# Merging the relation finish with the relational tables, moving root products, and rebuilding MLP and score stages of a graph kernel

### What is the reference?

```python
# layer 1: MLP on the node and the sum of its edge attributes
agg = segment_sum(edge_attr, dst)
h = silu(concatenate([x, agg], -1) @ W1 + b1) @ W2 + b2
x = layernorm(x + (x + layer_norm(h, gamma, beta)))
# layer 2: a score for each edge and relation (16), softmax, sums by relation
...
x = layernorm(x + node_part)            # node_part is x times a factor of the node
# layer 3: two relational convolutions (4 relations)
for W, root, bias in ((W1, root1, b1), (W2, root2, b2)):
    m = where(edge_type == r, x_src @ W[r]) * edge_weight
    h = segment_sum(m, dst) + h_in @ root + bias     # relu after the first
x = layernorm(x + h)
```

### What was edited?

The relation finish, its norm and the first table become one stage: the norm runs by groups, and a window's transpose and products start when its group is done. Root products leave the tables and stand at the head of the sums, read from the transposed features that the tables keep. The last rows are stored by groups. The MLP's norm uses `bn_stats` and `bn_aggr`, with the mean taken out of W2 and b2 ahead. In the score stage the queues of VectorE and ScalarE are unrolled, 32 of the 44 chunks pick nine tiles instead of eight, and 400 tiles are gathered instead of 432.

```diff
 def aggregate(acc, fill, scale, ring, roots):                 # the sums
     tensor:
+        pe.wait_ge(root_in.sem, root_in.at(16 * 2))
+        for n in range(NW):
+            if n >= BANKS:
+                pe.wait_ge(root_added.sem, root_added.at(1 + n - BANKS + 1))
+            pe.matmul(root_place(n), xt_all[:, n * P:(n + 1) * P], w_root[:, :], start=True, stop=True).then_inc(root_made.sem, 1)
     vector:
+        dve.tensor_copy(acc_w, bias) / dve.tensor_tensor(acc_w, residual, bias, ALU.add)
+        for n in range(NW):
+            dve.wait_ge(root_made.sem, root_made.at(n + 1))
+            dve.tensor_tensor(acc_w[:, n, :], acc_w[:, n, :], root_place(n), ALU.add).then_inc(root_added.sem, 1)
...
+def norm_factors(dve, link, y3, stats, mean_var, factor, measured, rooted, n):
+    for w in range(G):
+        last = dve.bn_stats(stats[:, w * 6:(w + 1) * 6], y3[:, w, :])
+    link(last)
+    for w in range(G):
+        last = dve.bn_aggr(mean_var[:, 2 * w:2 * w + 2], stats[:, w * 6:(w + 1) * 6])
+    link(last)
+    dve.sem_inc(measured.sem, 1)
+    dve.wait_ge(rooted.sem, rooted.at(n))
+    link(dve.reciprocal(factor[:, :], factor[:, :]))
...
 def layer_norm(x, y, rows_out=None):
+    for g in range(NG):
+        lo, hi = g * G, min((g + 1) * G, full)
+        sp.wait_ge(normed.sem, normed.at(g + 1))
+        sp.dma_start(rows_out[lo * P:hi * P, :].rearrange("(w p) c -> p w c", p=P), x3[:, lo:hi, :]).then_inc(stored.sem, 16)
...
 def mlp_layer(x):
     gpsimd:
-        pool.tensor_tensor(grouped(base), xg[:, 0:GD]..., by_window(beta_b), ALU.add).then_inc(based.sem, 1)
+        pool.tensor_tensor(base2[:, k, :], xg[:, 0:GD], xg[:, 0:GD], ALU.add).then_inc(doubled.sem, 1)
+        pool.tensor_tensor(both, both, by_window(beta_b), ALU.add).then_inc(based.sem, 1)
     vector:
-        norm_group(...); link(y * gamma_b); y + base; link(y + x); norm_group(...)
+        norm_factors(dve, link, y3, stats, mean_var, factor, measured, rooted, g * 2 + 1)
+        for w in range(G):
+            last = dve.scalar_tensor_tensor(y3[:, w, :], y3[:, w, :], factor[:, w:w + 1], gamma_b[:, :], ALU.mult, ALU.mult)
+        dve.tensor_tensor(y[:, :], y[:, :], base2[:, g % 2, :], ALU.add).then_inc(normed.sem, 1)
+        norm_factors(dve, link, y3, stats, mean_var, factor, measured, rooted, g * 2 + 2)
+        for w in range(G):
+            last = dve.tensor_scalar(to[:, w, :], y3[:, w, :], mean_var[:, 2 * w:2 * w + 1], factor[:, w:w + 1], ALU.subtract, ALU.mult)
...
 def relation_scores(...):
-    CT = 24
-    U = 8
-    FETCHED = TILES - U * NCH
+    CT = 40
+    U_MORE, U, PAIRS_MORE = 9, 8, 16
+    picks_of = lambda c: U_MORE if c < 2 * PAIRS_MORE else U
+    FETCHED = TILES - PICKS
     vector:
-        dve.sem_inc(issuing.sem, 1)            # beside each wait of a pick, twice
-    with dve.Fori(0, NPAIR - 1) as i:
-        for k in range(2):
-            score_chunk(i * 2 + k, k, i, True)
+    for c in range(NCH):
+        score_chunk(c, c % 2, c // 2, c < NCH - 1)
...
-def relation_finish(x, acc, rel_b, xnm):
-def rgcn_project(x, src, layer, acc, src4_tiles, place_of, ewn_e):
+def rgcn_tables(src, xt_all, layer, relations=None):
     AT_ONCE, PLACES, TURN = 4, 4, 4
     tensor:
+        def turn_x(t):
+            if relations:
+                pe.wait_ge(finished.sem, finished.at(last_group(t) + 1))
+            ... four transposes straight from src to ps_x ...
+        for n in range(NW):
+            if n % TURN == 0:
+                pe.wait_ge(xt_ready.sem, xt_ready.at(n // TURN + 1))
+                if n // TURN + 1 < TURNS:
+                    turn_x(n // TURN + 1)
+            if n >= PLACES:
+                pe.wait_ge(evacuated.sem, evacuated.at(n - PLACES + 1))
+            pe.matmul(place_in(n), xt_all[:, n * P:(n + 1) * P], w_all[:, :], start=True, stop=True).then_inc(made.sem, 1)
     scalar:
+        if relations:
+            act_e.activation(rel[:, :], rel[:, :], ACT.Exp).then_inc(exp_ready.sem, 1)
+            roots(2)
+        put_x(0)
+        for n in range(NW):
+            if n % TURN == 0 and n // TURN + 1 < TURNS:
+                roots(last_group(n // TURN + 1) + 2)
+                put_x(n // TURN + 1)
+            act_e.wait_ge(made.sem, made.at(n + 1))
+            act_e.copy(y4[:, h, at, :], place_in(n)).then_inc(evacuated.sem, 1)
     vector, first table only: the relation finish as before, then
+        for g in range(NG):
+            link(dve.tensor_tensor(y3, grouped_at(src, g), top[:, ws].unsqueeze(2).to_broadcast([P, G, D]), ALU.mult))
+            norm_factors(dve, link, y3, stats, mean_var, factor, measured, rooted, g + 1)
+            for w in range(G):
+                last = dve.tensor_scalar(to[:, w, :], y3[:, w, :], mean_var[:, 2 * w:2 * w + 1], factor[:, w:w + 1], ALU.subtract, ALU.mult)
+            link(last)
+            dve.sem_inc(finished.sem, 1)
```

More of the change, by code:

```diff
@@ L1417, in aggregate @@
                 ring_rows, pairs_in, stepped, place_of = ring
+                residual, xt_all, w_root, b_b, root_in = roots
+                root_made, root_added = signal("np_made"), signal("np_added")
+                root_place = lambda n: ps_s[:, n % BANKS * 512:n % BANKS * 512 + D]
                 with nc.Block() as block:
@@ L1547, in norm_scratch, with layer_norm @@
                     sb(stack, "ln_eps", [P, 1]))
[L1549 to L1562, removed]
+        def norm_factors(dve, link, y3, stats, mean_var, factor, measured, rooted, n):
[8 more added lines that the diff above has]
+            link(dve.reciprocal(factor[:, :], factor[:, :]))
+        def layer_norm(x, y, rows_out=None):
             done = ExitStack()
@@ L1712, in _ @@
                         dve.wait_ge(loaded.sem, 16 * 8)
-                        with dve.Fori(0, NG) as g:
+                        prep = chain(dve, prepared)
+                        prep(dve.memset(eps[:, :], EPS))
+                        w2_3 = w2[:, :].rearrange("p (k c) -> p k c", k=2)
+                        prep(dve.tensor_reduce(w2_mean[:, :], w2_3, AX.X, ALU.add))
+                        prep(dve.scalar_tensor_tensor(w2_3, w2_mean[:, :].unsqueeze(2).to_broadcast([P, 2, D]), -1.0 / D, w2_3,
+                                                      ALU.mult, ALU.add))
@@ L1714, in _ @@
+                        prep(dve.tensor_reduce(b2_mean[:, :], b2_b[:, :], AX.X, ALU.add))
+                        prep(dve.scalar_tensor_tensor(b2_b[:, :], b2_mean[:, :].to_broadcast([P, D]), -1.0 / D, b2_b[:, :],
+                                                      ALU.mult, ALU.add))
+                        assert prep.count[0] == PREPARED
+                        y3 = grouped(y)
+                        for g in range(NG):
                             link = chain(dve, chained, g * LINKS)
@@ L1730, in grouped_at @@
+                            link(last)
+                            assert link.count[0] == LINKS, link.count[0]
         def grouped_at(t, g):
@@ L1826, in relation_scores @@
             with done:
-                CT = 24
-                U = 8
-                FETCHED = TILES - U * NCH
+                CT = 40
+                U_MORE, U, PAIRS_MORE = 9, 8, 16
+                picks_of = lambda c: U_MORE if c < 2 * PAIRS_MORE else U
+                first_pick = [sum(picks_of(o) for o in range(c)) for c in range(NCH + 1)]
+                PICKS = first_pick[-1]
+                FETCHED = TILES - PICKS
                 ROUNDS = FETCHED // (2 * CT)
@@ L1913, in _, with rows @@
                     def _(sp):
-                        with sp.Fori(0, NPAIR) as i:
+                        def rows(i, per_chunk, ahead):
                             for k in range(2):
@@ L1921, in _ @@
                                 sp.sem_inc(issuing.sem, 1)
-                                sp.dma_start(lo3[:, k, :], lo_rows[0, bass.ds((FETCHED + c * U) * P, U * P)]
+                                sp.dma_start(lo3[:, k, 0:per_chunk * P], lo_rows[0, bass.ds((c * per_chunk + (FETCHED + ahead)) * P, per_chunk * P)]
                                              .partition_broadcast(P)).then_inc(lo_in[k].sem, 16)
+                        with sp.Fori(0, PAIRS_MORE) as i:
+                            rows(i, U_MORE, 0)
+                        with sp.Fori(PAIRS_MORE, NPAIR) as i:
+                            rows(i, U, 2 * PAIRS_MORE * (U_MORE - U))
                         sp.wait_ge(copied.sem, 1)
@@ L1929, in _ @@
                     def _(act_e):
-                        with act_e.Fori(0, NPAIR) as i:
-                            for k in range(2):
[L1932 to L1939, removed]
+                        for n in range(PICKS):
+                            act_e.wait_ge(found_s.sem, found_s.at(n + 1))
+                            act_e.wait_ge(taken.sem, taken.at(n))
+                            act_e.activation(spare[:, :], found3[:, n % 4, :], ACT.Copy,
```

(59 more changed lines are left out.)

280 lines of the change are left out of this document (145 added, 135 removed).

### Where does the old version spend its time?

How to read it: one execution, slowest core, us unless ns; L and a number is a source line. 1 busy time by engine, 2 the same in 40 slices (tenths; PEclk the granted TensorE clock), 3 DMA queues, 4 the chain that set the end, 5 groups by cost and what they waited for, 6 DMA issues and landing times. The chain is left out here.

```text
span 6913.3 us, 101646 instructions
## 1 busy us (share of the span) xinstructions
PE 3411.7 (49%) x20391; PEld 2719.2 (39%) x20393; DVE 3646.8 (53%) x8382; ACT 2133.5 (31%) x5725; POOL 3627.4 (52%) x3951
## 2 busy tenths in 40 slices
PE   5676666765656556535777603433323342233322
PEld 3565665654545445423333302223223232223222
DVE  5665665666656556576777699223222322223223
ACT  2455555533555555432444417200000020000001
POOL 2555555524555555412666404366666636666664
PEclk8777778777666666666888855766566676665665
DMA  5455445544333333301111100211111121111111
GB/s 185 127 150 151 147 145 150 153 132 126 110 110 108 108 110 108 111 19 55 60 58 59 37 0 0 97 43 45 44 45 45 45 98 44 44 45 44 45 44 50
DMA packets 371162, 569.85 MB, mean 82 GB/s; under 512 B 87174, under 2 KB 247588, under 8 KB 370468
## 3 DMA queue, kind: packets, MB, share of 16 engines
q0 software_dynamic: 140272, 311.94, 16.6%
q1 hardware_dynamic: 230708, 256.19, 11.3%
HBM read 508.98 MB, written 58.86 MB: 82 GB/s over the span
## 5 line engine op out<-in xcount | busy, mean ns | idle before, releaser
L882 POOL DMA_INDIRECT ring<-kv_table,idx x1568 | 1512.1, 964 | 1116.8 <-DMA ring<-kv_table,idx 660.9
L2258 POOL DMA_INDIRECT rows_in<-rel_table,idx x1568 | 1486.8, 948 | 820.7 <-DMA rows_in<-rel_table,idx 430.9
L1441 PE MATMUL ps_s<-rows_in,onehot 128*128 x3520 | 714.7, 385 | 1659.5 <-SPq L2274 1414.7
L1441 PEld LDWEIGHTS ps_s<-rows_in,onehot 128*128 128x128 f32 x3520 | 665.1, 290 | 1709.1 <-issue 1706.7
L1468 DVE TENSOR_TENSOR acc<-acc,ps_s 128x128 f32 x880 | 250.1, 284 | 1457.3 <-PE ps_s L1441 1439.8
L1027 PE MATMUL ps_s<-pv,lent 128*128 128x136 f32 x3520 | 832.3, 391 | 107.6 <-DVE acc L1092 107.1
L1027 PEld LDWEIGHTS ps_s<-pv,lent 128*128 128x128 f32 x3520 | 717.5, 284 | 145.5 <-DVE acc L1092 133.6
L1450 DVE TENSOR_SCALAR onehot<-iota_row,dloc_e,ewn_e 128x128 f32<-128x128 f32 x1772 | 546.2, 356 | 220.3 <-issue 177.8
L1109 DVE TENSOR_TENSOR key<-ps_q,key 128x528 f32<-128x528 f32 x440 | 306.3, 706 | 570.1 <-ACT pv L980 294.5
L979 ACT COPY key<-ring 128x256 f32 x880 | 352.8, 401 | 729.3 <-PE ps_s L1027 382.4
L1891 POOL DMA_INDIRECT from_src<-score_table,idx x432 | 421.0, 975 | 242.9 <-DMA from_src<-score_table,idx 119.0
(11 more groups left out here) (357 smaller groups left out, 4973.0 us busy)
## 6 DMA issues: line engine op xcount, KB each, us to landing
dl_row<-dloc_slots SPq DMA_DIRECT2D x132, 640.0 KB, 3.9
eb<-in_edge_attr SPq DMA_DIRECT2D x440, 128.0 KB
ring<-kv_table,idx POOLq DMA_INDIRECT x1568
rows_in<-rel_table,idx POOLq DMA_INDIRECT x1568
flags<-flag_rows SPq DMA_DIRECT2D x88, 168.0 KB
rel_table<-y_out SPq DMA_DIRECT2D x14, 1024.0 KB
lo_row<-lo_rows SPq DMA_DIRECT2D x44, 256.0 KB, 4.2
rel_table<-y_out SPq DMA_DIRECT2D x14, 768.0 KB, 3.5
```

What stands on the lines that cost most here:

```text
L882: pool.indirect_dma_start(ring3[:, s % (2 * RING), :], None, kv_table, bass.IndirectOffsetOnAxis(ap=idx[:, s:s + 1], axis=0))\
L1441: last_mm = pe.matmul(to, one(n, j), ring_rows(places[m], j), start=(j == 0), stop=(j == 1))
L2258: pool.indirect_dma_start(rows3[:, t, :], None, table, bass.IndirectOffsetOnAxis(ap=idx[:, t:t + 1], axis=0))\
```

### How long did it take before?

| | |
|---|---|
| Median of 3 runs | 6917.11 us (6913.35 to 6935.16) |
| Profiled execution | 6915.04 us |
| Its span | 6913.3 us |
| PE busy | 3411.7 us (49%) |
| VectorE busy | 3646.8 us (53%) |
| ScalarE busy | 2133.5 us (31%) |
| GpSimd busy | 3627.4 us (52%) |
| Mean granted TensorE clock | 0.685 |
| Relation scores | about 3185 to 3955 us |
| MLP, with its loads | about 3003 to 3170 us |
| Relation finish and its norm | about 4280 to 4337 us |
| First table, second table | about 4337 to 4424, 5603 to 5688 us |
| Last layer norm and store | about 6868 to 6913 us |

### Did it help?

New time over old: 0.9736, so faster.

The changed kernel took 6734.32 us (median of 8 runs, 6723.24 to 6749.59) against 6916.53 us before (8 runs, 6899.77 to 6935.16): a ratio of 0.9736 with a 95% interval of 0.9719 to 0.9753, 182 us less. The profiled execution took 6718.98 us; its span is 6716.6 us.

What follows compares the result with a forecast made beforehand. Barriers close each stage, so each is bounded by its own slowest engine and gains add: scores -8, MLP -28, relation finish with first table -36, second table -22, root products 0, end -10; sum -104, 6813 us, range 6765 to 6860.

Steps and rivals of the forecast that it cites:

- MLP, forecast -28: MLP stage: VectorE, busy over 80% of a group's 20.5 us, loses norm passes and the residual addition; 28 us less.
- 16.5 us a group: MLP: estimated time of a group after the change, where TensorE and ScalarE's table loads take over as bound.
- Scores, forecast -8: Relation scores: the pick loop ends the stage; 32 more picks add up to 43 us, unrolling returns some 50; -8, very uncertain.
- unrolled queues should take back about 0.1 us per pick and 0.4 us per chunk: Relation scores: saving expected from queues without loop registers, some 50 us in all.
- Relation finish and first table, forecast -36: Relation finish to first gather: products overlap the norm after two groups instead of following it; 142 us shrinks by 36.
- about 106 us: Relation finish with first table: expected stage length, with 52 us for 512-column products and transposes, overlapped after two norm groups.
- Second table, forecast -22: Second table: starts without the copy and the wait for loads and is shorter by a fifth; 22 us less.
- last norm and store, forecast -10: Kernel end: the final 13 us hold only the output store; by groups all but the last hides; 10 us less.
- Root products in the sums, forecast 0: Both sums: root products cost nothing, as GpSimd's gathers fill 56 pairs ahead while TensorE idles; 0 us.
- The way to no change: Scores and first table: picks cost 43 us, starved TensorE at 0.50 clock adds 17; 6917 us; chance of same 0.03.

### Why was the prediction wrong?

The forecast was 6813 us with a range of 6765 to 6860; the kernel took 6734. The direction was right and so were the stages that it named, but the gain was 182 us instead of 104, because three terms were sized too small, all in the same direction. The measured outcome comes from four gains of comparable size: MLP 52.5 us, relation finish with the first table 51.8, scores 36.6, second table 26.5. None is the cause alone; with the last norm's 9.3 they are 176.7 us of the 182. The two largest are a ring of waits in the MLP that opened while its arithmetic became shorter, and table products that now run beside the norm ahead of them.

**MLP, forecast -28, measured -52.5.** Here the reading failed and not only the size. The prediction took VectorE, busy over 80% of a group, for the bound, counted what it saves, and put the point where TensorE and ScalarE take over at 16.5 us a group. But VectorE waited in every group for the second product, and the wait led round a ring: VectorE from the addition of b2 to the use of the base (9.7 us), GpSimd's base and copy (3.02 and 1.56), TensorE's transposes and second product (1.75 and 4.62), and back, 20.7 us. A second base buffer, which the prediction did not mention, opened it. With one buffer again and the new arithmetic the stage grew by 27.0 us and a group took 18.0; with the old arithmetic and two buffers it grew by 38.2 and a group took 19.0. With both, a group takes 12.9 us, so the 16.5 at which other engines were to take over was too high as well: TensorE is now nearest to the bound, busy 18.48 of 20 us at the full clock in 3040 to 3060, and the statistics with their aggregation take 2.0 us of VectorE's time for each norm of a group. The Trainium skill, page "Perfetto Trace Analysis", section "Optimization Strategy", names the sign: the same gap repeating for a stretch of the kernel can mean that buffers are too few. The trace agrees: VectorE waited 2.40 and 2.19 us for the second product in successive groups, and GpSimd 16.61 us for the release of its one buffer.

**Scores, forecast -8, measured -36.6.** This is the largest miss. That the pick loop (product, multiplication on VectorE, sum on ScalarE) ended the stage was right. Mis-sized was the step "unrolled queues should take back about 0.1 us per pick and 0.4 us per chunk": two picks went from 2.69 to 2.37 us, so 0.16 us a pick and, by the gap ahead of a chunk's first pick (0.57 to 0.21), 0.36 a chunk. For 352 picks and 44 chunks that is 72 us, less 32 new picks at 1.19 us, 38, and leaves 34. The prediction also took the 32 additional picks as a price only. They are what makes the unrolling pay: with VectorE's and ScalarE's queues written out instead of looped but eight picks everywhere, the stage took 705.4 us in its trace, since 432 gathers then ended it, and the kernel was 36.9 us slower than the changed one, the whole of the scores' gain; with the queues looped and the additional picks the stage took 728.6. Before it was 694.6, with both 658.0. So the first half alone gains nothing, the second alone loses 34.0 us, and the two together gain 36.6.

**Relation finish and first table, forecast -36, measured -51.8.** The mechanism was right: with TensorE held until the whole norm was done the stage took 122.9 instead of 90.6 us. The step "about 106 us" was too long by 15. It counts 52 us for the products with their transposes, which leaves 54 for what stands ahead of the first product and behind the last, a term without rows. In the trace these were 36.7 us from the end of the relation sums to the first product, behind two groups of the norm as forecast, and 6.1 from the last product to the first gather, 43 together; the products took 47.8, since their first transposes ran ahead, behind one group. TensorE did not starve: the products began at 4214, and in 4220 to 4240 the granted clock was 1.00 and TensorE busy 20.00 of 20 us.

**Second table, forecast -22, measured -26.5; last norm and store, forecast -10, measured -9.3.** Near in both. The second table begins 7.6 us earlier behind the sums, without the copy and the wait for loads, and from its first transpose to its last product it takes 53.1 us instead of 71.5. The fifth block of columns alone, put back as an additional product, cost 10.6 and 11.1 us in the two tables.

**Root products in the sums, forecast 0.** Right: they take TensorE's and VectorE's time at the head of both sums, yet the sums did not become longer (2.8 and 3.9 us shorter, no more than traces of the same code differ), for GpSimd's gathers set their pace (944 ns each at the median, 1568 of them, with 1.25 us from one to the next inside a group of four).

**The way to no change** needed the additional picks at full price with nothing taken back, which the kernel with looped queues shows (34 us over the kernel before), and a starved TensorE at the 0.50 clock, which did not come: the products of a group take about 6.8 us (four windows in 3.87), the norm 5.9 to 7.8 us a group, the longer ones where it waits for ScalarE's roots, and with two groups' lead it ends 15 us before the last product.

Left open: softmax and relation sums are 6.3 us longer. In all six profiles in which GpSimd's gather buffer has halves of 40 places they took 343.5 to 344.3 us, with 24 places 337.6 and 338.9. The extra time lies between the last of the seven gathers that bring the picked scores back and the first transpose of the softmax, 8.7 us where it was 2.8. Its cause was not tried.

### What carries over to other kernels?

When an engine shows the same short wait in every round, follow the releasers round until they return to where they began; if they do, the period is the sum of the ring, and a busy share of 80% does not show the bound. Then try the buffer and the shorter arithmetic together: here they gave 52.5 us, with one buffer 25.5 and with the old arithmetic 14.3. Where two queues share one job and end within a few per cent of each other, a faster queue gives nothing until work moves to it: size the speed-up and the shift together. And overlap a norm with the products that follow it by groups when a group of the norm takes no longer than its products; the norm may even become slower by it, here 45.6 us instead of 33.0.

### What did the runs show of the hardware?

The clock of TensorE can stay low under full load. In the attention's second table, code that the change did not touch, TensorE was busy almost without a break in both kernels; in the kernel before it ran at 0.50, the 1.2 GHz level, for about 40 us, in the changed one for less than 20. Ahead of the table TensorE was nearly idle in both, busy 1.11 of 10 us at 0.50. These are stretches of the kernel before, and then the whole table in each (busy us of PE, PEld, DVE, ACT, POOL; granted clock; DMA share; GB/s):

```profile
1520.00:1540.00 20.00, 19.27 (x47) 9.33 (x47) 19.55 (x19) 5.85 (x14) 0.00 (x0) 0.50 0.43 136
1540.00:1560.00 20.00, 20.00 (x49) 9.42 (x48) 2.31 (x3) 6.22 (x15) 0.00 (x0) 0.50 0.23 79
1560.00:1580.00 20.00, 20.00 (x82) 10.32 (x81) 0.00 (x0) 10.37 (x25) 0.00 (x0) 0.94 0.36 121
...
1521.00:1584.00 63.00, 63.00 (x191) 30.75 (x189) 20.86 (x20) 24.37 (x60) 0.00 (x0) 0.67 0.34 112
```

```profile
1514.00:1563.00 49.00, 49.00 (x190) 24.66 (x188) 20.55 (x20) 24.46 (x60) 0.00 (x0) 0.90 0.44 144
```

The same 49 windows took 63 us at a mean of 0.67 and 49 us at 0.90. These 14 us are most of the 17.8 by which the attention differs between the two profiles. The change has no part in it: of the six altered kernels, all with that code unchanged, five took 59.8 to 68.5 us for this table and one 48.2. So a difference of 15 us between two single profiles of this kernel says nothing unless it is placed in a stage.

Work on GpSimd and on VectorE lengthens each other. In the MLP before, the centring and the square took 1.09 us each in a group's first norm and 1.72 and 1.70 us in its second, where GpSimd's base addition and copy run beside them; that is how the mean of 1409 ns comes about. The base addition took 3.02 us there, and 2.07 us at the shortest. From VectorE's timeline of the kernel before:

```profile
3061.92 1.09 DVE L1724 TENSOR_TENSOR y<-y,x 128x896 f32<-128x896 f32 x1
...
3064.16 1.72 DVE L1553 SCALAR_TENSOR_TENSOR y<-sums,y 128x896 f32<-128x896 f32 x1
...
3075.26 1.09 DVE L1553 SCALAR_TENSOR_TENSOR y<-sums,y 128x896 f32<-128x896 f32 x1
```

The Trainium skill, page "GPSIMD Engine Reference", section "Key points", says that GpSimd shares its memory interfaces with VectorE and contends with VectorE instructions that read two such inputs; the trace agrees, as both the centring and the square read two. Which side is held up varies: the addition of x also reads two and started together with the base addition, and kept its 1.09 us, while the base addition is the one that took 3.02.

Gathers were slower beside the unrolled queues (VectorE's and ScalarE's in the score stage), where VectorE works more densely: 432 of them spread over 668.2 us beside rolled queues and over 708.3 beside unrolled ones, and 400 over 615.5 beside rolled and over 630.7 to 642.1 in the five traces with unrolled ones. With 432 gathers the wait for landings grew from 119.0 to 169.2 us, which is more than the difference; why the landings came later is not settled.
